# DLRM tower: array 2 read from SBUF by both of its products, with another order at the first four tile boundaries

## The chip, the core and the metric

The kernel runs on one core of one Trainium2 chip. Times are device microseconds of one execution, the median of several where that is said. Everything is float32. The engines are named as in the profile: PE (TensorE), DVE (VectorE), ACT (ScalarE), POOL (GpSimd), SP (SyncE, which here only issues transfers).

## The reference, cut to what matters

```python
e = stack([tbl_f[ids[:, f]] for f in range(39)], axis=1)      # (2048, 39, 32): 39 lookups per sample
conv1 = einsum('bid,bjd,ijk->bkd', e, e, W1)                   # (2048, 128, 32), all pairs of fields
hidden1, final1 = conv1[:, :64], conv1[:, 64:]
conv2 = einsum('bid,bjd,ijk->bkd', e, hidden1, W2)
z = concatenate([final1, conv2], axis=1).sum(axis=2)
h = relu(concatenate([z, dense_ctx], 1) @ W_top1 + b_top1)     # 208 -> 512
h = relu(h @ W_top2 + b_top2)                                  # -> 256
y = h @ W_top3                                                 # -> 1
```

## The kernel before, in words

**Tiles.** The batch of 2048 is cut into 16 tiles of 128 samples, a tile into four quarters. A step n runs from 0 to 63: tile t = n // 4, quarter q = n % 4.

**Gather.** POOL fetches the rows of the tables: 39 indirect DMAs for a tile, 624 in all (L267), each with its 128 row numbers read from `ids_sb`. They land in one of two buffers `x_rows`. Two semaphores tell of two parts of a tile's fields: part 0 (the first 20) and part 1 (the other 19).

**Through DRAM and back.** SP's queue is one list in a fixed order. `store_x(t, k)` waits for part k of tile t's gather and writes it to `x_fields` in DRAM, fields first. `wrap_x(t)` repeats the first fields behind the last one. `load_arrays(t, q)` then loads four arrays of 117 x 1024 for a quarter: each is three copies of the 39 fields, shifted by different offsets, so that a product of two arrays holds the products of 117 pairs of fields. Three sets of arrays take turns, so a load of step n waits until PE has summed the product that used that array three steps earlier. In the loop over quarters the next tile's `store_x(t + 1, 0)` stands ahead of the loads of quarter 2, and `wrap_x(t + 1)` and `store_x(t + 1, 1)` stand ahead of the loads of quarter 3 (`STORE_AT`): the loads of step 4t + 3 are issued only when tile t + 1 is wholly gathered.

**Products.** DVE makes seven products for a step (`PRODUCTS`, `multiply`, L298 and L307). Each entry is (first factor, second factor, target): the first factor is a copy in PSUM of array 0, 1 or 2 (`held_ps`, two buffers in turn), made by ACT (`hold`), and the second is read from SBUF. ACT also makes the squares (`square`, L373).

**Sums and grams.** PE multiplies each product with its weights into `hidden_ps` (L518, 16 matmuls a product). DVE transposes the result into `hx` (`turn_hidden`), and the tile's own rows likewise (`turn_x`, L281). PE then makes the gram products of the step before (L536), two per step, set behind products 3 and 6; ACT copies each out of PSUM (`take_gram`, into `gram_h` and `gram_x`), spreads rows of x into `x_diag` (`spread_x`), and the sums over fields (L546, L551) and the small tower follow one tile later (`z_step`, `top1_step`, `top2_step`, `y_step`).

**ACT's order.** ACT is one queue too, in the order written in its loop: in step n it holds array 2 of step n + 1, and arrays 0 and 1 and the squares of step n + 2, with the copies of the gram products of step n - 1 between or behind them. In quarter 1:

```python
hold(ahead, 2)
if t:
    take_z(t - 1)
hold(ahead + 1, 0)
square(ahead + 1)
take_gram(n - 1, 0)
hold(ahead + 1, 1)
take_gram(n - 1, 1)
```

A gram product on PE waits for the copy of the one before the last, so what ACT waits for in `hold` can hold PE up.

Of the kernel before, what the change touches and what calls it, by code (L numbers as in the profile page):

```python
# [10 lines left out]
FIELDS = 39  # L11
# [48 lines left out]

PRODUCTS = ((0, 3, 4), (0, None, 5), (0, 1, 1), (1, 3, 6), (1, 2, 2), (2, 0, 0), (2, 3, 3))
CHUNKS = len(PRODUCTS)
# [5 lines left out]
STORE_AT = (2, 3)  # L68
HELD = 3

# [52 lines left out]
def dlrm_tower(nc, dense_t, ids, tables, w1_pairs, w1_mirrored, w1_final, w2_pairs,  # L123
               w_top1, b_top1, w_top2, b_top2, w_top3, y):
    ctx = ExitStack()
    with ctx:
# [18 lines left out]

        ids_sb = [sb(f"ids_sb{p}", [TILE, FIELDS], I32) for p in range(2)]
        x_rows = [sb(f"x_rows{p}", [TILE, FIELDS * DIM]) for p in range(2)]
# [25 lines left out]
        consts = sem("consts_loaded")  # L173
        ids_loaded = [sem(f"ids_loaded{p}") for p in range(2)]
        gathered = [[sem(f"gathered{p}_part{k}") for k in range(len(PARTS))] for p in range(2)]
        stored = [[sem(f"x_stored{p}_part{k}") for k in range(len(PARTS))] for p in range(2)]
        wrapped = [sem(f"x_wrapped{p}") for p in range(2)]
# [27 lines left out]
        @block.sync  # L205
        def _(sp):
            def load_ids(t):
                sp.dma_start(ids_sb[t % 2][:], ids[t * TILE:(t + 1) * TILE, :]).then_inc(ids_loaded[t % 2], 16)

            def store_x(t, k):  # L210
                f, fields = PARTS[k]
                sp.wait_ge(gathered[t % 2][k], 16 * fields * (t // 2 + 1))
                for q in range(QUARTERS):
                    rows = x_rows[t % 2][q::QUARTERS, f * DIM:(f + fields) * DIM].rearrange("b (f d) -> b f d", d=DIM)
                    to = x_fields[t][f:f + fields, q * QCOLS:(q + 1) * QCOLS].rearrange("f (b d) -> b f d", d=DIM)
                    sp.dma_start(to, rows).then_inc(stored[t % 2][k], 16)  # L216

            def wrap_x(t):
                sp.wait_ge(stored[t % 2][0], STORED * (t // 2 + 1))
# [17 lines left out]
            for t in range(2):  # L237
                load_ids(t)
# [5 lines left out]
            load_ids(2)  # L244
# [12 lines left out]
        @block.gpsimd  # L257
        def _(pool):
            for t in range(TILES):
                p = t % 2  # L260
                if t >= 2:
                    pool.wait_ge(x_turned, t - 1)
                    for k in range(len(PARTS)):
                        pool.wait_ge(stored[p][k], STORED * (t // 2))
                pool.wait_ge(ids_loaded[p], 16 * (t // 2 + 1))
                for f in range(FIELDS):
                    pool.indirect_dma_start(  # L267
                        out=x_rows[p][:, f * DIM:(f + 1) * DIM], out_offset=None,
                        in_=tables[f], in_offset=bass.IndirectOffsetOnAxis(ap=ids_sb[p][:, f:f + 1], axis=0),
                    ).then_inc(gathered[p][int(f >= PARTS[1][0])], 16)  # L270

        @block.vector
        def _(dve):
# [11 lines left out]
            def multiply(n, c):  # L285
                psum_m, sbuf_m, into = PRODUCTS[c]
# [8 lines left out]
                factor = held_ps[(HELD * n + psum_m) % 2]  # L295
                if c == REST:
# [3 lines left out]
                    return  # L300
                if c < 5:
                    dve.wait_ge(loaded[n % SETS][sbuf_m], 16 * len(OFFSETS[sbuf_m]) * (n // SETS + 1))
                if c == REST + 1:
                    dve.wait_ge(products, CHUNKS * n + c)
                if into < HELD and into != psum_m and c < 5:
                    dve.wait_ge(held, HELD * n + into + 1)
# [22 lines left out]
            for n in range(TOTAL + LEAD):  # L329
                t, q = divmod(n, QUARTERS)  # L330
                turned = n - 1 - LEAD
                if n == TOTAL:
                    turn_hidden(turned)
                    break
                if q == 0:
                    turn_x(t)
                for c in range(CHUNKS):
                    multiply(n, c)
                    if c == HIDDEN_TURN_AT[q] and turned >= 0:
                        turn_hidden(turned)  # L340
# [6 lines left out]
        def _(act):  # L347
# [103 lines left out]
            for n in range(TOTAL):  # L451
                t, q = divmod(n, QUARTERS)
                ahead = n + LEAD
                if q == 0:
                    hold(ahead, 2)
                    spread_x(t, 0, (0, 1))
# [6 lines left out]
                elif q == 1:  # L463
                    hold(ahead, 2)
                    if t:
# [4 lines left out]
                    hold(ahead + 1, 1)  # L470
                    take_gram(n - 1, 1)
                elif q == 2:
                    hold(ahead, 2)
                    spread_x(t, 1, (0, 1))
# [8 lines left out]
                else:  # L483
                    hold(ahead, 2)
                    if t and t % PAIR == 0:
# [133 lines left out]
def lay_out(inputs):  # L619
# [21 lines left out]
    for f in range(FIELDS):  # L641
# [5 lines left out]
        .reshape(TILES, QUARTERS, GRAM_STEPS, SIDES, GBLOCKS, SGROUPS, FIELDS)  # L647
        .transpose(0, 3, 5, 2, 4, 1, 6).reshape(BATCH, FIELDS),
        "w1_pairs": pairs,
# [27 lines left out]
```

## Time and profile before

| | |
|---|---|
| median of 3 runs | 903.68 us (903.04 to 906.33) |
| the profiled execution, its own time | 906.93 us |
| its span | 904.8 us |
| mean granted TensorE clock | 0.962 of full speed |
| busy: PE, PE weight load | 750.9 us (83%), 512.6 us |
| busy: DVE, ACT, POOL | 609.6 us (67%), 615.5 us (68%), 589.8 us (65%) |
| DMA | 153.89 MB, mean 170 GB/s |

The span runs from the first to the last instruction of the execution. The busy share is an average over the whole span, and an engine at 65% can still set the pace if what separates its instructions can't be shortened. So what matters is which engine the others wait for in each stretch, and this is what the chain that ended last and the lists of waits tell.

### The profile page before, as it was taken

The page shows a single profiled execution, that of the slowest core. Times are in us where ns is not written, and L with a number is a line of the kernel's source. Part 1 is how long each engine was busy: PE and PEld are TensorE (multiplying, and loading weights), DVE is VectorE, ACT ScalarE, POOL GpSimd, SP SyncE. Part 2 cuts the span into 40 slices and gives each one's busy share as a digit, 9 for nine tenths or more (in the row PEclk, how much of TensorE's full clock was granted, in tenths as well). Part 3 has the DMA queues.
Part 4 walks back from the last instruction along what each step waited for, and adds up shares of the span by engine and source line. Part 5 has one row for each costly group of instructions (what it writes and reads, how often), then busy time and mean ns, then how long its engine had stood idle before and what let it go on. Part 6 is the DMA issues. An engine that isn't in the chain of part 4 may idle for free.

```text
span 904.8 us, 25667 instructions
## 1 busy us (share of the span) xinstructions
PE 750.9 (83%) x10784; PEld 512.6 (57%) x10784; DVE 609.6 (67%) x550; ACT 615.5 (68%) x1002; POOL 589.8 (65%) x628
## 2 busy tenths in 40 slices
PE   0005298796999899999998999989989999889977
PEld 0002156464675667676665767566757666656756
DVE  2016397685679587887687777966887778776720
ACT  0003386784789678888878777867877787867851
POOL 6777777777777777777777777777777777400000
PEclk9999689898999999999999999999999999989988
DMA  5257686887788778888888888877887788865500
GB/s 160 43 98 157 149 210 159 210 181 181 166 197 217 177 176 189 201 204 196 193 191 209 198 186 194 200 183 178 189 222 177 195 192 195 189 178 135 123 1 1
DMA packets 146790, 153.89 MB, mean 170 GB/s; under 512 B 105138, under 2 KB 116004, under 8 KB 146292
## 3 DMA queue, kind: packets, MB, share of 16 engines
q1 hardware_dynamic: 126436, 141.86, 62.9%
q0 software_dynamic: 19968, 10.26, 9.2%
q8 instruction: 85, 1.39, 0.7%
q14 instruction: 29, 0.24, 0.1%
q10 hardware_dynamic: 272, 0.14, 0.1%
HBM read 141.94 MB, written 15.47 MB: 174 GB/s over the span
## 4 chain that ended last, share of the span: by engine, by line
POOL 65%; issue 21%; PE 10%; DMA 1%; ACT 1%; SPq 1%; POOLq 0%; ACTq 0%
POOL x_rows L267 65%; PE hidden_ps L518 4%; PE aux_ps L536 2%; PE aux_ps L551 1%; PE aux_ps L576 1%; PE aux_ps L546 1%; SPq L216 1%; DMA array<-x_fields 1%; DMA x_rows<-in_tbl,ids_sb 0%; PE aux_ps L565 0%; ACT gram_x L349 0%; PE aux_ps L566 0%; ACT gram_h L349 0%; DMA ids_sb<-in_ids 0%; PE aux_ps L584 0%
## 5 line engine op out<-in xcount | busy, mean ns | idle before, releaser
L267 POOL DMA_INDIRECT x_rows<-in_tbl,ids_sb x624 | 589.6, 945 | 192.5 <-issue 189.9
L307 DVE TENSOR_TENSOR array<-held_ps,array 117x1024 f32<-117x1024 f32 x256 | 302.0, 1214 | 50.6 <-ACT held_ps L349 44.7
L349 ACT ACTIVATE held_ps<-array 117x1024 f32<-117x1024 f32 x192 | 196.2, 1022 | 157.7 <-DMA array<-x_fields 149.3
L518 PE MATMUL hidden_ps<-pairs,w_pair 117*32 117x256 f32 (+1 forms) x3072 | 206.3, 399 | 72.3 <-DVE pairs L307 67.2
L518 PE MATMUL hidden_ps<-array,w_pair 117*32 117x256 f32 x4096 | 248.8, 383 | 1.0 <-issue 1.0
L307 DVE TENSOR_TENSOR pairs<-held_ps,array 117x1024 f32<-117x1024 f32 x128 | 154.5, 1207 | 125.4 <-DMA array<-x_fields 85.2
L536 PE MATMUL aux_ps<-x_diag,hx 64*128 64x80 f32 x2048 | 149.9, 288 | 65.9 <-ACT gram_x L349 42.4
L536 PEld LDWEIGHTS aux_ps<-x_diag,hx 64*128 64x128 f32 x2048 | 130.2, 195 | 120.6 <-ACT gram_x L349 56.0
L518 PEld LDWEIGHTS hidden_ps<-array,w_pair 117*32 117x32 f32 x4096 | 126.0, 110 | 87.4 <-issue 6.6
L518 PEld LDWEIGHTS hidden_ps<-pairs,w_pair 117*32 117x32 f32 (+1 forms) x3072 | 96.3, 114 | 139.6 <-issue 83.5
L349 ACT ACTIVATE gram_h<-aux_ps 64x320 f32<-64x320 f32 x256 | 110.2, 430 | 38.7 <-PE aux_ps L536 31.7
L349 ACT ACTIVATE gram_x<-aux_ps 64x320 f32<-64x320 f32 x256 | 111.0, 433 | 3.0
L349 ACT ACTIVATE x_diag<-hx 32x640 f32<-32x640 f32 x128 | 102.0, 797 | 2.3
L298 DVE TENSOR_TENSOR pairs<-held_ps,array 39x1024 f32<-39x1024 f32 x64 | 77.8, 1216 | 31.8 <-DMA array<-x_fields 29.6
L551 PE MATMUL aux_ps<-gram_h,w_second 128*128 128x128 f32 x640 | 76.0, 278 | 0.0
L551 PEld LDWEIGHTS aux_ps<-gram_h,w_second 128*128 128x128 f32 x640 | 73.0, 192 | 2.9 <-issue 2.9
L373 ACT ACTIVATE pairs<-array 39x1024 f32<-39x1024 f32 x64 | 67.1, 1048 | 0.8
L281 DVE STREAM_TRANSPOSE hx<-x_rows 128x1248 f32<-128x1248 f32 x16 | 37.8, 2364 | 38.6 <-DMA x_rows<-in_tbl,ids_sb 38.6
L315 DVE STREAM_TRANSPOSE hx<-hidden_ps 128x512 f32<-128x512 f32 x64 | 45.2, 706 | 8.9 <-PE hidden_ps L518 8.9
L546 PE MATMUL aux_ps<-gram_x,w_final 128*64 128x128 f32 x640 | 40.6, 284 | 4.7 <-ACT gram_x L349 4.0
L546 PEld LDWEIGHTS aux_ps<-gram_x,w_final 128*64 128x64 f32 x640 | 37.0, 142 | 11.6 <-ACT gram_x L349 10.5
L418 ACT ACTIVATE top<-aux_ps,bias 128x256 f32<-128x256 f32 x48 | 20.1, 472 | 23.7 <-PE aux_ps L576 12.4
(23 smaller groups left out, 158.7 us busy)
## 6 DMA issues: line engine op xcount, KB each, us to landing
array<-x_fields SPq DMA_DIRECT2D x768, 156.0 KB
x_rows<-in_tbl,ids_sb POOLq DMA_INDIRECT x624
x_fields<-x_rows SPq DMA_DIRECT2D x64, 80.0 KB
x_fields<-x_fields SPq DMA_DIRECT2D x16, 320.0 KB
x_fields<-x_rows SPq DMA_DIRECT2D x64, 76.0 KB
w_second<-in_w_pairs SPq DMA_DIRECT2D x1, 1280.0 KB
w_final<-in_w_final SPq DMA_DIRECT2D x1, 640.0 KB
wt<-in_w_top SPq DMA_DIRECT2D x1, 512.0 KB
```

Of the source, the lines that this page charges most:

```text
L267: pool.indirect_dma_start(out=x_rows[p][:, f * DIM:(f + 1) * DIM], out_offset=None, in_=tables[f], in_offset=bass.IndirectOffsetOnAxis(ap= ...
L281: nc.vector.transpose(hx[p][:, :, HID:HID + FIELDS].rearrange("p (q l) f -> p f l q", q=QUARTERS), x_rows[p][:].rearrange("p (f l q) -> p ...
L298: nc.vector.tensor_tensor(bufs[into][0:FIELDS, :], factor[0:FIELDS, :], bufs[1][SHIFTED:SHIFTED + FIELDS, :], ALU.mult).then_inc(products, 1)
L307: nc.vector.tensor_tensor(bufs[into][0:rows, :], factor[0:rows, :], bufs[sbuf_m][0:rows, :], ALU.mult).then_inc(products, 1)
L315: nc.vector.transpose(out, hidden_ps[n % 2][:].rearrange("p (h l d) -> p h l d", h=KHALVES, d=DIM))\
L349: return nc.scalar.activation(out, in_, ACT.Copy)
L373: nc.scalar.activation(bufs[PRODUCTS[REST][2]][SHIFTED:SHIFTED + FIELDS, :], bufs[0][0:FIELDS, :], ACT.Square).then_inc(squared, 1)
L418: last = nc.scalar.activation(out[:, m, :], bank[:, k * WIDE:(k + 1) * WIDE], ACT.Relu, bias=bias[:, m:m + 1])
L518: last = nc.tensor.matmul(hidden_ps[n % 2][KTILE * g:KTILE * (g + 1), h * half:(h + 1) * half], w_pair[0:rows, c, h * KTILE:(h + 1) * KTIL ...
L536: last = nc.tensor.matmul(aux_ps[r][:, k * GCOLS:(k + 1) * GCOLS], hx[t % 2][rows, block, :], x_diag[rows, block, :, :, :].rearrange("p g ...
L546: last = nc.tensor.matmul(bank[HID * half:HID * (half + 1), 0:TILE], w_final[:, f, :], gram_x[:, f, :], start=f < 2, stop=f >= HALF_F - 2)
L551: last = nc.tensor.matmul(bank[:, 0:TILE], w_second[:, f, :], gram_h[:, f, :], start=f == 0, stop=f == HALF_F - 1)
```

## The change

1. **Array 2 is no longer held.** `HELD` falls from 3 to 2: ACT copies arrays 0 and 1 alone, and `hold(ahead, 2)` goes from each quarter. The products (2, 0, 0) and (2, 3, 3) take array 2 from SBUF as their first factor, and their second factor is in SBUF as before. The product (1, 2, 2), which overwrites array 2, goes behind them, to the end.
2. **Other order at the boundaries of tiles 0 to 3** (`GATHER_BOUND = 4`). For these, SP puts `wrap_x(t + 1)` and `store_x(t + 1, 1)` behind the loads of quarter 3. ACT takes the gram products ahead of the holds in quarters 2 and 3. In quarter 0 of tiles 1 to 4 DVE does `turn_hidden` ahead of `turn_x`. From tile 4 on the order is the one of before.
3. **Row numbers.** They lie in one tile `ids_sb` of 128 x 624, loaded by two DMAs at the start (tile 0's, then all the others'), in place of one DMA a tile.
4. **Semaphores of the stores.** Part 1 has one for each quarter, so the loads of a quarter wait for that quarter's store alone.

```diff
-PRODUCTS = ((0, 3, 4), (0, None, 5), (0, 1, 1), (1, 3, 6), (1, 2, 2), (2, 0, 0), (2, 3, 3))
+PRODUCTS = ((0, 3, 4), (0, None, 5), (0, 1, 1), (1, 3, 6), (2, 0, 0), (2, 3, 3), (1, 2, 2))
-HELD = 3
+GATHER_BOUND = 4
+HELD = 2
-        ids_sb = [sb(f"ids_sb{p}", [TILE, FIELDS], I32) for p in range(2)]
+        ids_sb = sb("ids_sb", [TILE, TILES * FIELDS], I32)
...
             def load_arrays(t, q):
                 n = t * QUARTERS + q
+                sp.wait_ge(stored_once[t % 2][q], 16 * (t // 2 + 1))
                 if q == 0:
-                    sp.wait_ge(stored[t % 2][1], STORED * (t // 2 + 1))
...
             for t in range(TILES):
                 for q in range(QUARTERS):
-                    if q == STORE_AT[0] and t + 1 < TILES:
-                        store_x(t + 1, 0)
-                    if q == STORE_AT[1] and t + 1 < TILES:
-                        wrap_x(t + 1)
-                        store_x(t + 1, 1)
-                        if t + 3 < TILES:
-                            load_ids(t + 3)
+                    if t + 1 < TILES:
+                        if q == STORE_AT[0]:
+                            store_x(t + 1, 0)
+                        if q == STORE_AT[1] and t >= GATHER_BOUND:
+                            wrap_x(t + 1)
+                            store_x(t + 1, 1)
                     load_arrays(t, q)
+                if t + 1 < TILES and t < GATHER_BOUND:
+                    wrap_x(t + 1)
+                    store_x(t + 1, 1)
...
             def multiply(n, c):
-                if c == 0 or PRODUCTS[c - 1][0] != psum_m:
-                    dve.wait_ge(held, HELD * n + psum_m + 1)
+                if first < HELD:
+                    dve.wait_ge(held, HELD * n + first + 1)
+                    factor = held_ps[first]
+                else:
+                    dve.wait_ge(loaded[n % SETS][first], 16 * len(OFFSETS[first]) * (n // SETS + 1))
+                    factor = bufs[first]
...
+                gather_bound = q == 0 and 0 < t <= GATHER_BOUND
+                if gather_bound:
+                    turn_hidden(turned)
                 if q == 0:
                     turn_x(t)
...
                 elif q == 1:
-                    hold(ahead, 2)
...
+                elif q == 3 and t < GATHER_BOUND:
+                    if t and t % PAIR == 0:
+                        take_top2(t - 1)
+                        take_y(t - 1)
+                    take_gram(n - 1, 0)
+                    take_gram(n - 1, 1)
+                    hold(ahead + 1, 0)
+                    square(ahead + 1)
+                    hold(ahead + 1, 1)
```

## Rows read from the trace of the kernel before

**Rows 1.** The chain that ended last: shares of the span by engine.
```profile
POOL 65%; issue 21%; PE 10%; DMA 1%; ACT 1%; SPq 1%; POOLq 0%; ACTq 0%
```

**Rows 2.** POOL's gathers: duration ns min/median/max, first and last start; what they waited for.
```profile
L267 POOL DMA_INDIRECT x_rows<-in_tbl,ids_sb x624: 940/944/1332, 3.0 to 781.6; - x156
...
  issue: 189.9, 623
```

**Rows 3.** SP's queue: whom it waited for, us in total, times, longest.
```profile
SPq L216 <- DMA x_rows<-in_tbl,ids_sb: 127.2, 17, 22.2
```

**Rows 4.** The chain, 781 to 806 us: start us, us, what.
```profile
781.59 4.44 DMA x_rows<-in_tbl,ids_sb
786.05 0.60 SPq L216
...
789.03 3.03 SPq L216
...
792.10 1.26 SPq L233
...
793.82 5.16 DMA array<-x_fields
799.00 1.03 ACT held_ps L349
...
802.94 2.00 PE aux_ps L536 x16
804.94 1.42 PE hidden_ps L518 x9
```

**Rows 5.** Stretches of the span: us, busy of each engine, clock, DMA share, GB/s.
```profile
67.00:200.00 133.00, 95.24 (x1423) 61.19 (x1425) 93.08 (x84) 85.67 (x128) 100.51 (x107) 0.88 0.79 181
600.00:782.00 182.00, 171.46 (x2516) 115.57 (x2516) 139.31 (x126) 143.13 (x233) 137.49 (x147) 0.98 0.83 191
799.00:873.00 74.00, 70.89 (x1012) 47.34 (x1006) 48.09 (x44) 55.26 (x94) 0.00 (x0) 0.95 0.45 118
```

**Rows 6.** SP's timeline at the boundary to tile 14: start us, us.
```profile
739.84 2.65 SPq L216 DMA_DIRECT2D x_fields<-x_rows  x4
```

**Rows 7.** Timeline, POOL and DVE near 14, 308 and 750 us: start us, us.
```profile
14.27 0.63 DVE L328 TENSOR_TENSOR w_pair<-w_pair,gram_h 117x448 f32<-117x448 f32 x1 [6.68 <-DMA bias<-in_b_top]
14.38 1.33 POOL L267 DMA_INDIRECT x_rows<-in_tbl,ids_sb  x1 [0.30 <-issue]
16.02 0.94 POOL L267 DMA_INDIRECT x_rows<-in_tbl,ids_sb  x1 [0.30 <-issue]
308.15 0.26 DVE L321 TENSOR_TENSOR z_ctx<-z_ctx,z_odd 64x128 f32<-64x128 f32 x1
308.19 1.04 POOL L267 DMA_INDIRECT x_rows<-in_tbl,ids_sb  x1 [0.30 <-issue]
309.54 0.94 POOL L267 DMA_INDIRECT x_rows<-in_tbl,ids_sb  x1 [0.30 <-issue]
750.36 0.94 POOL L267 DMA_INDIRECT x_rows<-in_tbl,ids_sb  x1 [0.30 <-issue]
750.42 0.26 DVE L321 TENSOR_TENSOR z_ctx<-z_ctx,z_odd 64x128 f32<-64x128 f32 x1
```

**Rows 8.** DVE's groups in 0 to 783 us: count | busy, mean ns | idle before.
```profile
L307 DVE TENSOR_TENSOR array<-held_ps,array 117x1024 f32<-117x1024 f32 x232 | 273.7, 1214 | 42.1 <-ACT held_ps L349 36.7 <-issue 0.4
L298 DVE TENSOR_TENSOR pairs<-held_ps,array 39x1024 f32<-39x1024 f32 x58 | 70.5, 1216 | 30.1 <-DMA array<-x_fields 28.1 <-PE hidden_ps L518 1.1
```

**Rows 9.** DVE's timeline: three products one behind the other.
```profile
72.46 3.49 DVE L307 TENSOR_TENSOR array<-held_ps,array 117x1024 f32<-117x1024 f32 x3
```

**Rows 10.** The page's group of ACT's holds.
```profile
L349 ACT ACTIVATE held_ps<-array 117x1024 f32<-117x1024 f32 x192 | 196.2, 1022 | 157.7 <-DMA array<-x_fields 149.3
```

**Rows 11.** PE's timeline at the boundaries to tiles 2 and 3.
```profile
166.44 2.00 PE L536 MATMUL aux_ps<-x_diag,hx 64*128 64x80 f32 x16 [5.35 <-ACT gram_x L349]
217.02 1.79 PE L536 MATMUL aux_ps<-x_diag,hx 64*128 64x80 f32 x14 [6.84 <-ACT gram_x L349]
```

More of the change, by code:

```diff
@@ L173, in dlrm_tower @@
         consts = sem("consts_loaded")
-        ids_loaded = [sem(f"ids_loaded{p}") for p in range(2)]
+        ids_loaded = [sem("first_ids_loaded"), sem("other_ids_loaded")]
         gathered = [[sem(f"gathered{p}_part{k}") for k in range(len(PARTS))] for p in range(2)]
-        stored = [[sem(f"x_stored{p}_part{k}") for k in range(len(PARTS))] for p in range(2)]
+        stored = [sem(f"x_twice_stored{p}") for p in range(2)]
+        stored_once = [[sem(f"x_once_stored{p}_{q}") for q in range(QUARTERS)] for p in range(2)]
         wrapped = [sem(f"x_wrapped{p}") for p in range(2)]
@@ L215, in store_x @@
                     to = x_fields[t][f:f + fields, q * QCOLS:(q + 1) * QCOLS].rearrange("f (b d) -> b f d", d=DIM)
-                    sp.dma_start(to, rows).then_inc(stored[t % 2][k], 16)
+                    sp.dma_start(to, rows).then_inc(stored_once[t % 2][q] if k else stored[t % 2], 16)
             def wrap_x(t):
-                sp.wait_ge(stored[t % 2][0], STORED * (t // 2 + 1))
+                sp.wait_ge(stored[t % 2], STORED * (t // 2 + 1))
                 sp.dma_start(x_fields[t][FIELDS:XROWS, :].rearrange("f (q c) -> (f q) c", q=QUARTERS),
@@ L235, in load_arrays @@
                           .then_inc(loaded[n % SETS][m], 16)
-            for t in range(2):
-                load_ids(t)
+            for part, cols in enumerate((slice(0, FIELDS), slice(FIELDS, TILES * FIELDS))):
+                sp.dma_start(ids_sb[:, cols], ids[:, cols]).then_inc(ids_loaded[part], 16)
             for dst, src in CONSTS:
@@ L262, in _ @@
                     pool.wait_ge(x_turned, t - 1)
-                    for k in range(len(PARTS)):
-                        pool.wait_ge(stored[p][k], STORED * (t // 2))
-                pool.wait_ge(ids_loaded[p], 16 * (t // 2 + 1))
+                    pool.wait_ge(stored[p], STORED * (t // 2))
+                    for q in range(QUARTERS):
+                        pool.wait_ge(stored_once[p][q], 16 * (t // 2))
+                pool.wait_ge(ids_loaded[int(t > 0)], 16)
                 for f in range(FIELDS):
@@ L285, in multiply @@
             def multiply(n, c):
-                psum_m, sbuf_m, into = PRODUCTS[c]
+                first, sbuf_m, into = PRODUCTS[c]
                 rows = product_rows(c)
                 bufs = pairs[n % SETS]
-                if c == 0 or PRODUCTS[c - 1][0] != psum_m:
-                    dve.wait_ge(held, HELD * n + psum_m + 1)
+                if first < HELD:
[4 more added lines that the diff above has]
+                    factor = bufs[first]
                 if into >= ARRAYS and n >= SETS:
@@ L294, in multiply @@
                     dve.wait_ge(squared, n + 1)
-                factor = held_ps[(HELD * n + psum_m) % 2]
                 if c == REST:
@@ L300, in multiply @@
                     return
-                if c < 5:
-                    dve.wait_ge(loaded[n % SETS][sbuf_m], 16 * len(OFFSETS[sbuf_m]) * (n // SETS + 1))
+                dve.wait_ge(loaded[n % SETS][sbuf_m], 16 * len(OFFSETS[sbuf_m]) * (n // SETS + 1))
                 if c == REST + 1:
                     dve.wait_ge(products, CHUNKS * n + c)
-                if into < HELD and into != psum_m and c < 5:
                     dve.wait_ge(held, HELD * n + into + 1)
@@ L338, in _ @@
                     multiply(n, c)
-                    if c == HIDDEN_TURN_AT[q] and turned >= 0:
+                    if c == HIDDEN_TURN_AT[q] and turned >= 0 and not gather_bound:
                         turn_hidden(turned)
@@ L463, in _ @@
                 elif q == 1:
-                    hold(ahead, 2)
                     if t:
@@ L471, in _ @@
                     take_gram(n - 1, 1)
+                elif q == 2 and t < GATHER_BOUND:
+                    spread_x(t, 1, (0, 1))
+                    if t and t % PAIR == 0:
+                        take_top1(t - 1)
+                    take_gram(n - 1, 0)
+                    take_gram(n - 1, 1)
+                    spread_x(t, 1, (2, 3))
+                    hold(ahead + 1, 0)
+                    square(ahead + 1)
+                    hold(ahead + 1, 1)
+                elif q == 3 and t < GATHER_BOUND:
+                    if t and t % PAIR == 0:
+                        take_top2(t - 1)
+                        take_y(t - 1)
+                    take_gram(n - 1, 0)
+                    take_gram(n - 1, 1)
+                    hold(ahead + 1, 0)
+                    square(ahead + 1)
+                    hold(ahead + 1, 1)
                 elif q == 2:
-                    hold(ahead, 2)
                     spread_x(t, 1, (0, 1))
@@ L483, in _ @@
                 else:
-                    hold(ahead, 2)
                     if t and t % PAIR == 0:
```

7 lines of the change are left out of this document (2 added, 5 removed).

## The prediction

> **What bounds the kernel now.** I read the busy shares first, then the chain that ended last, because PE is the busiest engine (83%) and the chain does not go through it: it is POOL and the issue time between POOL's instructions for 86% of the span, and PE for 10% [rows 1]. POOL's own instructions explain this. It issues 624 indirect DMAs of 0.944 us, the first at 3.0 and the last at 781.6 us, and it waited for nothing but issue time [rows 2]. That is one in (781.6 - 3.0) / 623 = 1.250 us, or 48.7 us for a tile of 39. Nothing shortens it, and whatever makes one of these instructions longer moves all that follow.
>
> The next question is whether the rest waits for the gathers or only runs beside them. SP waited 127.2 us for gathered rows [rows 3]. The chain at the last boundary shows the coupling [rows 4]: the last gather (start 781.59) lands at 786.03, SP stores it at 786.05, and loads step 59's arrays from 792.10; array 0 has landed at 799.00 and ACT's `hold(59, 0)` starts at that instant. Behind this hold in ACT's queue stand the copies of the gram product, and PE's next gram product starts at 802.94, step 58's sums at 804.94. From there PE is busy for 70.89 of 74 us [rows 5] and the tail of small steps ends the span at 904.8. So the end is the last gather's start + 17.4 us (to the landing of array 0) + 105.8 us (904.8 - 799.0), and the last part is PE's work, dense.
>
> PE has a little room otherwise: between 600 and 782 us it is busy 171.46 of 182 us, DVE 139.31 [rows 5]. The kernel is bound by POOL, with PE 6% behind it.
>
> **The change, part by part.**
>
> *The 64 holds of array 2.* They cost ACT 1.02 us each, 65 us together [rows 10]. ACT's idle time is 157.7 us ahead of its holds, nearly all of it waiting for arrays [rows 10], and no ACT work stands on the chain but what follows the landing at 799.0. Removing them is worth 0 us at the end: what hides it is the gather.
>
> *Two products of a step with both factors in SBUF.* For DVE itself I take no change. The trace has no 1024-wide product from SBUF alone. The nearest is the weight sum (117 x 448, both inputs in SBUF): 0.63 us [rows 7], and 576 more elements at the rate between it and the 128-wide sum of 0.26 us, 0.37/320 us an element, would give 1.29 us; the products now take 1.21 us and follow each other in (3.49 - 1.21) / 2 = 1.14 us [rows 8, 9]. An extra 0.08 us on 128 products is 10 us of DVE, and DVE is idle 43 of the 182 us in the stretch above [rows 5]. Hidden; 0 us, at most 0 to 1 us in the tail.
>
> For POOL it is another matter, and this decides the forecast. The kernel has two kinds of DVE instruction with both inputs in SBUF, the weight sum (once) and `sum_z1` (16 times). When the weight sum ran from 14.27 to 14.90, POOL's gather that started at 14.38 took 1.33 us instead of 0.94, and the next one started 1.64 us later instead of 1.25. When a `sum_z1` ran from 308.15 to 308.41, the gather that started at 308.19 took 1.04 us [rows 7]. These two are the longest of all 624. Both end 0.82 us after the DVE instruction did (15.71 and 14.90; 309.23 and 308.41). The case at 750 us shows the other side: there the gather started 0.06 us before the DVE instruction and took its usual 0.94 [rows 7]. So a gather that starts while DVE runs an instruction with two SBUF inputs waits until 0.94 - 0.82 = 0.12 us before that instruction's end, and one that has started is left alone. Hundreds of gathers that started under products with a PSUM factor took 0.94 [rows 2, 8].
>
> The Trainium skill says the same of the port ("SBUF — State Buffer", SBUF: two separate sides): VectorE and GpSimd share a port pair, held as an exclusive lock for a whole instruction, which a DVE instruction with two SBUF inputs takes against a GpSimd one that reads SBUF. By its figure a blocked operation is free about 115 ns after DVE's end. The two rows agree on who waits; whether DVE in turn waits for the whole GpSimd instruction, as that rule reads, is weighed as rival 3.
>
> Now the sum. The products (2, 0, 0) and (2, 3, 3) become the fifth and sixth of a step and follow each other directly, except in quarter 2, where a `turn_hidden` of 0.7 us stands between them. POOL starts a gather every 1.25 us at a moment that has nothing to do with DVE's. Take the first product from 0 to 1.21 and the second from 1.14 to 2.35.
> - First product: a start at u between 0 and 1.09 is held for 1.09 - u. On average 1.09^2 / (2 x 1.25) = 0.48 us.
> - Second product, if POOL gets in between: a gather held by the first ends at 1.21 + 0.82 = 2.03, the next starts at 2.33, 0.02 us before the second product ends: no wait. Only if the first product met no start (u from 1.14 to 1.25, chance 0.09) does the second one hold it, for about 1.04 us: 0.09 us. Together 0.57 us for a pair.
> - Quarter 2: the second product runs from about 1.85 to 3.06, the next gather starts at 2.34 and waits to 2.94: 0.60 us in the 87% of cases where the first held it, and some 0.5 us in the rest: 0.48 + 0.52 + 0.07 = 1.07 us.
> - A tile: 3 x 0.57 + 1.07 = 2.8 us. Of the 64 steps 58 have their products before the last gather has ended [rows 8], 14.5 tiles: 40.6 us.
>
> The other bound for the same term is that POOL gets no gap between two products that overlap by 0.07 us. Then every pair holds one start from u to 2.23, 2.23 - 0.62 = 1.6 us; a tile is 3 x 1.6 + 1.07 = 5.9 us and the sum 85 us. I take the first, because the gather has been asking for a microsecond when the first product ends, and because both rows show the release to within 0.01 us, as from a hand-over and not from a poll.
>
> *The boundaries of tiles 0 to 3.* There step 4t + 3's loads no longer wait for the next gather, and gram copies no longer stand behind holds that wait. Such waits cost PE 5.35 and 6.84 us at the boundaries to tiles 2 and 3 [rows 11], and the stretch from 67 to 200 us has PE busy 95 of 133 [rows 5]. The compute will run ahead of where it was by perhaps 10 us in tiles 1 to 4. None of it reaches the end: POOL does not wait for compute before [rows 2], so its gathers come no earlier, and from tile 4 on the order of SP and ACT is that of the last boundary, where everything after 786 us hangs on the last gather [rows 4]. 0 us.
>
> *Row numbers and semaphores.* 14 fewer DMAs of SP, which has waits to spare [rows 3]. Part 1's per-quarter semaphore could let step 60's loads go earlier, but PE reaches step 60 long after. At the last boundary the stores took 6.01 us (786.05 to 792.06), four of them, where the boundary before shows 2.65 [rows 4, 6]. With gathers 5% slower, loads pile up less in front of it; I take 2 of these 3.4 us back.
>
> **The sum.** Span 904.8 + 40.6 - 2 = 943.4 us. The median of the runs (903.7) is 1.1 us under this execution's span, so 942 us.
>
> **The rivals.**
> 1. *POOL is held through both products* (the upper bound above): 904.8 + 85 - 2 - 1.1 = 987 us. For it: one product starts 0.07 us before the last has ended [rows 9]. Against it: the sharp release in both rows.
> 2. *Not slower: the two long gathers don't carry over.* The held time may not scale with the width of the instruction, for instance if DVE keeps the port only while it starts. It decides from a delay under 4.5 / 58 = 0.08 us a pair, since 4.5 us is 0.5% of the time and about what a measurement of this kernel can tell from no change. Then the gathers end at 782.5 as before and the time is 904.8 - 2 - 1.1 = 902 us, 899 to 905. Against it: the 0.63 us instruction held the gather for 0.39 us and the 0.26 us one for 0.10, in each case exactly to its end less 0.12 [rows 7].
> 3. *DVE waits for POOL too, instruction by instruction.* A product then starts at the end of a gather, the next gather 0.30 us later waits 1.21 - 0.12 - 0.30 = 0.79 us, and this twice in a step: 58 x 1.58 = 92 us, 993 us. This is what the exclusive lock of the Trainium skill ("SBUF — State Buffer", SBUF: two separate sides) comes to, if read for both sides. Against it: the `sum_z1` that started 0.06 us into a gather of 0.94 ran its usual 0.26 us at once [rows 7].
> 4. *The early boundaries do reach the end.* The waits of PE at the first boundaries fall away, 16 us with those not shown as rows, and the time is 888 us. This needs the last boundary to be bound by backlog on PE and not by the gather; PE did end step 57 at 800.0, 1 us after the landing at 799.0, so it is near, but its next gram product waited for ACT [rows 4].
>
> **How the numbers follow.** The forecast (POOL held, and let in between) 0.55, with 930 to 955 as its own range: 0.45 to 0.9 us a pair. Rival 1: 0.24. Rival 2: 0.08. Rival 3: 0.04. Rival 4: 0.04. The remaining 0.05 is a held time of the right kind but smaller, 0.1 to 0.4 us a pair (906 to 926 us). The range that leaves out no more than 2 in 10 must take in the forecast and rival 1: 924 to 990 us. Faster by over 0.5%: 0.04, rival 4 alone. Within 0.5%: 0.08. Slower: 0.88.
>
> **What would show it.** Right: gathers longer than 0.95 us, about one or two in each step until POOL's end, each ending 0.82 us after a product with two SBUF factors; POOL's last gather at 782 + 41 = 823 us; POOL's busy time up by 41 us to 631; the stretch from the last gather's start to the end still 121 to 123 us; the tail from the landing of step 59's array 0 still 106 us. SP's wait for gathered rows grows, PE's busy share falls to about 80% with its busy time the same. Rival 1 shows gathers of up to 3.1 us and a last gather near 867. Rival 2 shows no gather above 1.1 us. Rival 3 shows products of 1.6 us or gaps in front of them. Wrong altogether would be a last gather at 782 with an end well before 899, or POOL waiting for something other than issue.

## The result and the profile after

The changed kernel takes 936.83 us (median of 4 runs, 936.15 to 937.53), the one before 904.36 us (median of 4). The ratio is 1.0362 with a 95% interval of 1.034 to 1.0385: 3.6% slower. The forecast was 942 us, with a range of 924 to 990.

The first view to open is again the chain that ended last, shares of the span by engine. Here it is after the change:

```profile
POOL 67%; issue 20%; PE 10%; ACT 1%; DMA 1%; POOLq 0%; SPq 0%; ACTq 0%
```

It has the shape of [rows 1]: the end still hangs on POOL's gathers. What changed is how long they take. POOL's instructions after the change (duration ns min/median/max, first and last start), what they waited for, and the page's group with the mean:

```profile
L269 POOL DMA_INDIRECT x_rows<-in_tbl,ids_sb x624: 940/944/1996, 2.9 to 818.3; - x156
...
  issue: 189.9, 623
L269 POOL DMA_INDIRECT x_rows<-in_tbl,ids_sb x624 | 626.5, 1004 | 192.4 <-issue 189.9
```

Beside [rows 2]: the median is the same 944 ns, POOL still waits for nothing but issue time, but the longest instruction is 1996 ns and the last one starts at 818.3 us instead of 781.6. So a minority of long instructions moved the end of the gathers by 36.7 us. Counted from the trace, 85 of the 624 are lengthened (955 ns or more), by 37.5 us in sum. Of these, 67 wait for one of the new products (35.8 us), 13 for a small `sum_z1` (1.0 us) and one for the sum of the weights at the start (0.45 us): the instructions with two SBUF inputs. The other four have no such instruction beside them (0.2 us in sum, most of it at the very first gather).

One of them beside DVE's timeline (start us, us; DVE's row holds two products):

```profile
269.08 2.34 DVE L310 TENSOR_TENSOR array<-array 117x1024 f32<-117x1024 f32 x2
269.21 1.89 POOL L269 DMA_INDIRECT x_rows<-in_tbl,ids_sb  x1 [0.31 <-issue]
271.41 0.94 POOL L269 DMA_INDIRECT x_rows<-in_tbl,ids_sb  x1 [0.30 <-issue]
```

The reader is to see three things. The gather starts 0.13 us into the first of the two products with both factors in SBUF, and ends at 271.10, which is 0.82 us after that product's end (it starts at 269.08 and takes 1.2 us, so it ends near 270.28), as the two long gathers of the kernel before did [rows 7]. It does not wait for the second product, which runs to 271.42: POOL gets in between. And its successor starts at 271.41, just as the second product ends, and takes its usual 0.94 us.

Then the chain from the last gather on (start us, us, what), to be read beside [rows 4]:

```profile
818.35 2.45 DMA x_rows<-in_tbl,ids_sb
820.81 0.59 SPq L216
...
822.82 0.64 SPq L216
...
824.55 5.09 DMA array<-x_fields
829.66 1.03 ACT held_ps L355
...
833.61 2.00 PE aux_ps L557 x16
```

From the last gather's start to the hold of step 59 it is 11.3 us (before 17.4), and from the hold to the end of the span at 935.6 us 105.9 us (before 105.8). The three parts account for the whole difference of the spans: 36.8 - 6.1 + 0.1 = 30.8 = 935.6 - 904.8.

ACT shed the 64 holds, and DVE's new kind of product costs it what the old one did. Groups after the change (busy us, mean ns, idle before):

```profile
L355 ACT ACTIVATE held_ps<-array 117x1024 f32<-117x1024 f32 x128 | 130.7, 1021 | 158.2 <-DMA array<-x_fields 157.1
L310 DVE TENSOR_TENSOR array<-array 117x1024 f32<-117x1024 f32 x128 | 150.8, 1208 | 0.0
```

65.5 us less of ACT's work [rows 10] turned into nothing: ACT's idle time ahead of its holds is the same 158 us. The product from SBUF alone takes 1208 ns against 1214 with a factor in PSUM [rows 8].

### The profile page after: what moved, and what is told of

It is laid out like the page before. It is cut to its first block, busy times and chain, and to the rows that moved or that the text cites. A ratio compares the mean times of both kernels' runs of the same rounds, so it can differ in the third digit from the quotient of the medians.

```text
span 935.6 us, 25716 instructions
## 1 busy us (share of the span) xinstructions
PE 767.4 (82%) x10784; PEld 520.9 (56%) x10784; DVE 607.3 (65%) x550; ACT 552.4 (59%) x938; POOL 626.7 (67%) x628
## 4 chain that ended last, share of the span: by engine, by line
POOL 67%; issue 20%; PE 10%; ACT 1%; DMA 1%; POOLq 0%; SPq 0%; ACTq 0%
POOL x_rows L269 67%; PE hidden_ps L539 4%; PE aux_ps L557 2%; PE aux_ps L572 1%; PE aux_ps L597 1%; PE aux_ps L567 1%; DMA array<-x_fields 1%; PE aux_ps L586 0%; ACT gram_x L355 0%; PE aux_ps L587 0%; ACT gram_h L355 0%; SPq L216 0%; DMA x_rows<-in_tbl,ids_sb 0%; POOLq L128 0%; PE aux_ps L605 0%
## 5 line engine op out<-in xcount | busy, mean ns | idle before, releaser
L269 POOL DMA_INDIRECT x_rows<-in_tbl,ids_sb x624 | 626.5, 1004 | 192.4 <-issue 189.9
L539 PE MATMUL hidden_ps<-pairs,w_pair 117*32 117x256 f32 (+1 forms) x3072 | 209.7, 405 | 67.2 <-DVE pairs L310 65.7
L539 PE MATMUL hidden_ps<-array,w_pair 117*32 117x256 f32 x4096 | 258.3, 395 | 0.1
L557 PE MATMUL aux_ps<-x_diag,hx 64*128 64x80 f32 x2048 | 153.5, 293 | 91.2 <-ACT gram_x L355 51.2
L355 ACT ACTIVATE held_ps<-array 117x1024 f32<-117x1024 f32 x128 | 130.7, 1021 | 158.2 <-DMA array<-x_fields 157.1
L557 PEld LDWEIGHTS aux_ps<-x_diag,hx 64*128 64x128 f32 x2048 | 133.5, 199 | 145.8 <-ACT gram_x L355 59.7
L539 PEld LDWEIGHTS hidden_ps<-array,w_pair 117*32 117x32 f32 x4096 | 129.4, 114 | 93.6 <-issue 15.9
L310 DVE TENSOR_TENSOR array<-held_ps,array 117x1024 f32<-117x1024 f32 x128 | 156.1, 1219 | 32.1 <-ACT held_ps L355 22.7
L310 DVE TENSOR_TENSOR array<-array 117x1024 f32<-117x1024 f32 x128 | 150.8, 1208 | 0.0
```

Source lines behind the costliest of these rows:

```text
L269: pool.indirect_dma_start(out=x_rows[p][:, f * DIM:(f + 1) * DIM], out_offset=None, in_=tables[f], in_offset=bass.IndirectOffsetOnAxis(ap= ...
L310: nc.vector.tensor_tensor(bufs[into][0:rows, :], factor[0:rows, :], bufs[sbuf_m][0:rows, :], ALU.mult).then_inc(products, 1)
L355: return nc.scalar.activation(out, in_, ACT.Copy)
L539: last = nc.tensor.matmul(hidden_ps[n % 2][KTILE * g:KTILE * (g + 1), h * half:(h + 1) * half], w_pair[0:rows, c, h * KTILE:(h + 1) * KTIL ...
L557: last = nc.tensor.matmul(aux_ps[r][:, k * GCOLS:(k + 1) * GCOLS], hx[t % 2][rows, block, :], x_diag[rows, block, :, :, :].rearrange("p g ...
```

## The experiments

Every kernel was timed beside the kernel before on the same chip; the ratio is to it. "Held" sums are the lengthening of gathers over 944 ns, counted from the trace.

**1. The parts apart.** First all of the change but the array 2 part: `HELD` stays 3, the products keep their old order, and `hold(ahead, 2)` stands in each quarter (in quarter 3 of tiles 0 to 3 behind the gram copies).

```diff
-PRODUCTS = (..., (1, 3, 6), (2, 0, 0), (2, 3, 3), (1, 2, 2))
-HELD = 2
+PRODUCTS = (..., (1, 3, 6), (1, 2, 2), (2, 0, 0), (2, 3, 3))
+HELD = 3
```

> All of the change but its first part: array 2 is copied to PSUM again and the products stand in their old order; the boundaries of tiles 0 to 3, the one tile of row numbers and the semaphores are those of the change. Theory (the whole loss is POOL's gathers held by products with two SBUF factors, and the early boundaries don't reach the end): no gather longer than 1.35 us, last gather starts at 781.6 us, time 898 to 906 us, the same as before. Rival A (the row numbers in one wide tile, or the new order, make part of the loss): gathers start later than 1.250 us apart on average, or the time is over 908. Rival B (the early boundaries reach the end): 888 us.

Measured: 903.76 us, ratio 0.9996 (0.9975 to 1.0017). The last gather starts at 781.3 us, the longest takes 1235 ns. Parts 2 to 4 of the change are worth nothing, as forecast; rivals A and B fall.

Then the array 2 part alone, on the kernel before:

```diff
-PRODUCTS = (..., (1, 3, 6), (1, 2, 2), (2, 0, 0), (2, 3, 3))
-HELD = 3
+PRODUCTS = (..., (1, 3, 6), (2, 0, 0), (2, 3, 3), (1, 2, 2))
+HELD = 2
...
-                    hold(ahead, 2)
```

> The first part alone on the kernel before: array 2 not held, its two products read both factors from SBUF and stand fifth and sixth; order at the boundaries, row numbers and semaphores as before. Theory: the last gather starts at 816 to 821 us, some 85 gathers are held, 36 us in sum, the time is 935 to 941 us. Rival (the boundaries hide or add part): more than 1% away from the 936.8 us of the whole change.

Measured: 938.85 us, ratio 1.0381 (1.0343 to 1.0418); 83 gathers lengthened, 35.4 us in sum.

```profile
L267 POOL DMA_INDIRECT x_rows<-in_tbl,ids_sb x624: 940/947/1992, 2.9 to 817.1; - x156
```

This part alone is the whole loss. One more run keeps the new order of the products but leaves array 2 in PSUM, since order and SBUF factor changed together:

```diff
-PRODUCTS = (..., (1, 3, 6), (1, 2, 2), (2, 0, 0), (2, 3, 3))
+PRODUCTS = (..., (1, 3, 6), (2, 0, 0), (2, 3, 3), (1, 2, 2))
```

> The kernel before with the new order of the products alone: (2, 0, 0), (2, 3, 3), (1, 2, 2) at the end, array 2 still copied to PSUM and still the first factor of its two products. Theory (the second SBUF input is the cause, not the order): POOL's gathers stay at 0.94 us, the last starts at 781.6 us, the time is 900 to 912 us; the upper end allows for ACT, whose copy of array 0 for the next step now waits for the last product of a step. Rival (the order of the products or the later release of array 2 is what slows): 925 us or more.

Measured: 907.99 us, ratio 1.0028 (1.001 to 1.0046); the last gather at 781.0 us.

```profile
L267 POOL DMA_INDIRECT x_rows<-in_tbl,ids_sb x624 | 589.1, 944 | 192.4 <-issue 189.9
```

The gathers are untouched, so the second SBUF factor is the cause and not the order. The order itself costs 0.3%; what it costs was not followed up, but in this run only 28% of the chain is POOL and 32% is PE.

**2. The beat.** The forecast said that of two adjacent products the second costs almost nothing, because a held gather restarts POOL's beat at a place where its successor falls just behind the second product. If so, the same two products with one PSUM product between them must cost twice as much:

```diff
-PRODUCTS = (..., (1, 3, 6), (2, 0, 0), (2, 3, 3), (1, 2, 2))
+PRODUCTS = (..., (2, 0, 0), (1, 3, 6), (2, 3, 3), (1, 2, 2))
```

> The whole change, with one PSUM product, (1, 3, 6), moved between the two SBUF products: order (2, 0, 0), (1, 3, 6), (2, 3, 3), (1, 2, 2). Same instructions, same widths. Theory (a gather held by the first product restarts POOL's beat at its end: the next one starts 1.12 us later, which lies just behind an adjacent second product but inside one that starts 2.28 us after the first): in quarters 0, 1 and 3 the second product now holds a gather nearly every time, for about 1.0 us, and in quarter 2 for 0.5 us; 0.41 + 1.0 and 0.41 + 0.5 us a pair make 5.1 us a tile, 75 us in all against 37, so the time is about 975 us (960 to 985) and the last gather starts near 857. Rival (each SBUF product costs POOL the same 0.41 us by chance, wherever it stands): 48 us in all, 948 us. Rival (adjacent products are worse, as POOL finds no gap): under 937 us.

Measured: 974.13 us, ratio 1.0766 (1.0708 to 1.0824). POOL's and DVE's timelines in one step (start us, us):

```profile
411.87 1.18 DVE L310 TENSOR_TENSOR array<-array 117x1024 f32<-117x1024 f32 x1
412.51 1.36 POOL L269 DMA_INDIRECT x_rows<-in_tbl,ids_sb  x1 [0.30 <-issue]
412.97 1.21 DVE L310 TENSOR_TENSOR pairs<-held_ps,array 117x1024 f32<-117x1024 f32 x1
414.11 1.21 DVE L310 TENSOR_TENSOR array<-array 117x1024 f32<-117x1024 f32 x1
414.18 1.96 POOL L269 DMA_INDIRECT x_rows<-in_tbl,ids_sb  x1 [0.31 <-issue]
```

The first gather ends at 413.87, 0.82 us after the first product (413.05). Its successor starts 0.30 us later, at 414.18, only 0.07 us into the second product, and pays nearly all of it. The second product holds 1.00, 0.98 and 1.00 us a step in quarters 0, 1 and 3, and 0.37 in quarter 2, where a transpose stands between them too; the sum is 77 us, and the last gather starts at 858.6 us. Both rivals fall.

**3. More of them.** The first product of a step, (0, 3, 4), reads array 0 from SBUF too, where it stands:

```diff
+                if c == 0:
...
+                    factor = bufs[first]
```

> The whole change, and the first product of each step, (0, 3, 4), reads array 0 from SBUF as well (array 0 is still held for the others). A third product with two SBUF factors, with three PSUM products between it and the pair. Theory: it holds 0.41 us of gather a step as the first of a pair does, 59 x 0.41 = 24 us more: last gather near 842 us, time 955 to 967 us. Rival (the loss is a price of the pair or of array 2's part alone, or it saturates): under 945 us.

Measured: 975.31 us, ratio 1.0792 (1.0744 to 1.084); the last gather at 852.2 us, 71.2 us held. Only the place of one factor has changed here, as array 0 is still copied, and 55 gathers now wait for this product. A third product costs more, but this is above the 955 to 967 us that the theory gave. The trace shows where I erred: the new product holds 0.67, 0.80, 0.58 and 0.33 us in the four quarters, not 0.41 (two gathers, shown below, left out). Its start isn't random to POOL's beat. Where a step follows the last at once, it starts some 3.4 us after the pair of the step before began, and that pair's held gather has its successors at 2.33 and 3.58 us, the latter inside it. The step's own pair still costs about 0.55 us.

The two gathers left out are the longest of all runs, 2.16 and 2.15 us, longer than one product can make them. The first of them (start us, us):

```profile
157.15 0.27 DVE L327 TENSOR_TENSOR z_ctx<-z_ctx,z_odd 64x128 f32<-64x128 f32 x1
157.22 2.16 POOL L269 DMA_INDIRECT x_rows<-in_tbl,ids_sb  x1 [0.30 <-issue]
157.34 1.21 DVE L313 TENSOR_TENSOR pairs<-array 117x1024 f32<-117x1024 f32 x1
```

The gather started under `sum_z1`, and the new product followed with the usual overlap of 0.07 us. The gather ended at 159.38, which is 0.82 us after the end of the product and not of the sum. So POOL was not let in between these two, in neither of the two cases where a gather met them, though it was between two products. Why they differ is open.

The same three products side by side, (0, 3, 4) placed directly ahead of the pair:

```diff
-PRODUCTS = ((0, 3, 4), (0, None, 5), (0, 1, 1), (1, 3, 6), (2, 0, 0), (2, 3, 3), (1, 2, 2))
+PRODUCTS = ((1, 3, 6), (0, None, 5), (0, 1, 1), (0, 3, 4), (2, 0, 0), (2, 3, 3), (1, 2, 2))
...
+                if c == 3:
...
+                    factor = bufs[first]
```

> The whole change, with (0, 3, 4) reading array 0 from SBUF too, and placed directly ahead of the pair, so that three SBUF products follow each other without a gap: order (1, 3, 6), rest, (0, 1, 1), (0, 3, 4), (2, 0, 0), (2, 3, 3), (1, 2, 2). Theory (POOL's beat: the start after a held one comes 2.33 us after the first product's start, free if nothing follows the second product, inside a third one): 0.41 + 0.1 + 1.0 us a step in quarters 0, 1 and 3 and 1.0 us in quarter 2, 78 us in all, 978 us, like the run with the two products apart. Rival (a run of adjacent products costs POOL only at its first, as in the pair): 40 us in all, under 945 us.

Measured: 982.64 us, ratio 1.0875 (1.0838 to 1.0912); 77.6 us held, the last gather at 858.4 us. The third of three holds 0.95, 0.95 and 0.87 us a step in quarters 0, 1 and 3, the second 0.07, 0.07 and 0.15. One step, the second DVE row being the second and third product:

```profile
300.52 1.18 DVE L313 TENSOR_TENSOR pairs<-array 117x1024 f32<-117x1024 f32 x1
301.15 1.37 POOL L269 DMA_INDIRECT x_rows<-in_tbl,ids_sb  x1 [0.30 <-issue]
301.62 2.35 DVE L313 TENSOR_TENSOR array<-array 117x1024 f32<-117x1024 f32 x2
302.82 1.96 POOL L269 DMA_INDIRECT x_rows<-in_tbl,ids_sb  x1 [0.30 <-issue]
```

So what a product costs is set by where it stands to the last held gather. The time is a little above what POOL explains (858.4 + 117 = 975, against a span of 977.7). DVE also waited 263 us, the start of the kernel included, for ACT's copy of array 1, which the first product of a step now needs; that this makes the difference was not shown.

**4. Shorter instructions.** Each SBUF product is issued as two instructions of 512 columns, with the waits on DVE's own products that this needs:

```diff
+                parts = 2 if first >= HELD else 1
...
+                for k in range(parts):
+                    cols = slice(k * QCOLS // parts, (k + 1) * QCOLS // parts)
+                    last = nc.vector.tensor_tensor(bufs[into][0:rows, cols], factor[0:rows, cols], ...)
+                last.then_inc(products, 1)
```

> The whole change, but each of the two SBUF products is issued as two instructions of 512 columns. Same data, same sums; DVE also waits for its own earlier products ahead of them. Theory (a gather is held to 0.12 us before the end of the one instruction that runs when it starts, so the held time goes with the width of an instruction): an instruction of about 0.68 us holds 0.56 us at most, a start that was held once finds its next start 1.25 us later beside the windows again, and the mean is 0.3 us a step: 18 us of held gathers in place of 36, no gather held by more than 0.6 us, time 914 to 926 us. Rival (POOL waits until DVE has no more two-SBUF work queued, or pays a fixed price for each such instruction): 937 us or more.

Measured: 914.59 us, ratio 1.0107 (1.0076 to 1.0137). POOL's and DVE's groups:

```profile
L269 POOL DMA_INDIRECT x_rows<-in_tbl,ids_sb x624 | 602.9, 966 | 192.5 <-issue 189.9
L317 DVE TENSOR_TENSOR array<-array 117x512 f32<-117x512 f32 x256 | 161.5, 686 | 0.0
```

The same data cost POOL 13.9 us instead of 37.5, no gather is lengthened by more than 0.52 us, and the last starts at 795.0. POOL gets in between the halves too, and the held time goes with the width of the one that runs. The theory had 18 us of held gathers and 914 to 926 us.

**5. The boundaries.** Parts 2 to 4 were worth nothing in tiles 0 to 3. With the new order at all boundaries (`GATHER_BOUND = TILES`), once with array 2 held in PSUM and once in SBUF:

> Parts 2 to 4 of the change with the new order at all 15 boundaries in place of the first four, array 2 copied to PSUM. Theory A (read from the last boundary: step 59 no longer waits for the last gather, so only steps 60 to 63 and the tail stand behind it): last gather at 781.6 us, about 17 us to the first hold of step 60, 42 us of PE and 34 us of tail: 875 us. Theory B (the new order makes a boundary slower than the gather, as tiles 1 to 4 of the run of the boundaries alone suggest, 113.4 to 278.3 us for three of them, 55 us each): 15 boundaries at 55 us end near 980 us, and POOL waits for x_turned.

> The whole change with the new order at all 15 boundaries. Theory A: last gather near 818 us, 11 us to the hold, 42 us of PE, 34 us of tail: 905 to 912 us. Theory B (tiles 1 to 4 of the changed kernel took 53.8 us each): about 955 us.

Measured: 996.63 us, ratio 1.101 (1.0987 to 1.1033), and 948.93 us, ratio 1.0475 (1.0441 to 1.0508). Theory A falls in both. Theory B comes near: it gave about 980 and 955 us, and in the first run POOL did wait for `turn_x`, 54.1 us in all. The chain of the second runs mostly through PE, and through POOL for 14% only:

```profile
PE 59%; POOL 14%; issue 11%; DVE 7%; ACT 7%; DMA 1%; DVEq 0%; SPq 0%; POOLq 0%; ACTq 0%
```

Here dropping the copies of array 2 (with the order of the products, which changed too) does pay: 949 us against 997. DVE's waits for ACT's copies fall from 213 to 143 us; whether these waits make the whole difference was not taken apart. So the copies are worth 0 us where the gather hides them, and not in every order.

The new order has two halves, SP's and ACT's (with DVE's). They were taken apart in two runs. In the first, the kernel before gets SP's half alone, at all boundaries:

```diff
-                    if q == STORE_AT[1] and t + 1 < TILES:
-                        wrap_x(t + 1)
-                        store_x(t + 1, 1)
-                        if t + 3 < TILES:
-                            load_ids(t + 3)
                     load_arrays(t, q)
+                if t + 1 < TILES:
+                    wrap_x(t + 1)
+                    store_x(t + 1, 1)
+                    if t + 3 < TILES:
+                        load_ids(t + 3)
```

> The kernel before with one move: at all 15 boundaries SP puts the next tile's wrap and second store behind the loads of quarter 3. The orders of ACT and DVE, the copy of array 2 and the order of the products are those of before. Theory (in the two runs with the new order everywhere it was ACT's new order that cost, since the holds then stand behind gram copies that wait for PE): this kernel is no slower than before, 896 to 908 us, and 4 us faster at best, since PE ended step 57 at 800.0 and began step 58 at 804.9. Rival (the store behind loads that wait for PE delays the next tile at every boundary): 940 us or more.

The other is the whole change, with the new orders of ACT and DVE at all boundaries and SP's order of before at all:

> The whole change with the new orders of ACT and DVE at all 15 boundaries, while SP keeps the order of before at all of them. Theory (ACT's order costs): 945 to 955 us, as with all of the new order everywhere (949 us). Rival (SP's order costs): 937 us or less, as the whole change.

Measured: SP's half alone takes 891.61 us, ratio 0.9876 (0.986 to 0.9893); ACT's and DVE's half takes 961.17 us, ratio 1.065 (1.0632 to 1.0668), above the 945 to 955 us of its theory and 24 us above the whole change. The first is 1.2% faster than the kernel before, the fastest kernel of this study, and by more than the 4 us that I allowed. Its gathers and its last boundary in the chain:

```profile
L267 POOL DMA_INDIRECT x_rows<-in_tbl,ids_sb x624: 940/944/1077, 2.9 to 780.9; - x156
...
780.89 7.54 DMA x_rows<-in_tbl,ids_sb
788.45 0.61 SPq L216
...
796.82 5.54 DMA array<-x_fields
```

and its stretch from 782 to 858 us (PE, weight load, DVE, ACT, POOL busy, clock):

```profile
782.00:858.00 76.00, 74.70 (x1098) 50.86 (x1096) 51.86 (x49) 55.76 (x96) 0.00 (x0) 1.00 0.46 126
```

POOL sets the pace as before. But step 59 is loaded without the last gather, so what stands behind the gather is less: from its last start to the end of the span it is 889.4 - 780.9 = 108.5 us instead of 123.2. The tile that lost its wait for the gather keeps PE at work meanwhile.

SP's half helps on top of the other one as well: with both the ratio is 1.0475, with ACT's and DVE's alone 1.065.

In the second, ACT's copies of array 0 and 1 stand behind gram copies that wait for PE, and DVE waits for ACT; its waits (us in total, times, longest), which were 31.7 and 36.0 us in the kernel before:

```profile
ACT gram_h L352 <- PE aux_ps L554: 170.6, 89, 3.8
...
DVE pairs L307 <- ACT held_ps L352: 92.5, 49, 3.9
```

Which of ACT's and DVE's moves costs most was not separated.

**6. A gram copy ahead of the hold.** The 2.97 us that PE waited at the last boundary of the kernel before, taken by itself: in quarter 1, one of ACT's gram copies goes ahead of each hold.

```diff
+                    take_gram(n - 1, 0)
                     hold(ahead + 1, 0)
                     square(ahead + 1)
-                    take_gram(n - 1, 0)
-                    hold(ahead + 1, 1)
                     take_gram(n - 1, 1)
+                    hold(ahead + 1, 1)
```

> The kernel before, with one edit: in quarter 1 ACT copies the gram products of the step before ahead of the holds of the step after next. At the last boundary PE's gram product waited 2.97 us for a copy that stood behind the hold of step 59. Theory (this wait lies on the path at the end): 3 to 4 us less at the last boundary, 900 us, POOL as before. Rival (the gram copies go early and the hold then waits for PE's gram product, so that DVE starts later): 904 us or more.

Measured: 908.33 us, ratio 1.0027 (1.0009 to 1.0045). The theory falls. Its chain, shares of the span by engine:

```profile
PE 50%; POOL 24%; issue 11%; ACT 9%; DVE 3%; DMA 2%; SPq 1%; DVEq 0%; POOLq 0%; ACTq 0%
```

It has left POOL's gathers. Around their end it runs along PE, dense to 808 us, then over ACT's gram copies, a hold (810.01 us) and the product behind it. So PE's own work and the holds make a second path of nearly the length of POOL's, and nothing is gained by taking one wait off it.

## Why the prediction was right, step by step

**The bound.** Right. POOL's beat sets the pace before and after, and the path behind the last gather is the one named: the hold of step 59, then 105.9 us of mostly dense PE (forecast 106).

**The holds at 0 us, DVE at 0 us.** Right: ACT's idle time did not change, and the SBUF product takes 1208 ns. My upper estimate of 1.29 us for it, from the 448- and 128-wide sums, was too high.

**The held gathers, 40.6 us.** Right in mechanism and 10% too large. Measured 36.7 us of the last start. By its terms, from the trace: the first product of a pair holds 0.41 us on average (forecast 0.48), an adjacent second one 0.12 (0.09), the second one in quarter 2 0.48 (0.59). The 67 gathers held by products make 35.8 us of the forecast's 40.6. What was mis-sized is above all the first term (0.07 us in 58 steps, 4 us), which took POOL's starts to be random to DVE's. With 58 starts the difference may be chance; that the starts need not be random is shown by the run with a third product. One small term was missing: `sum_z1` held one gather in the kernel before and holds 13 now, 1.0 us. And one reading of the rows was wrong: the second longest of the 624 gathers before was not the one under `sum_z1` (1.04 us) but the first of all, at 3.0 us, with 1.08 us and no instruction with two SBUF inputs beside it. It takes 1.08 us in every run, and the argument does not need it.

**From the last gather to the hold, 2 us less.** Too small: it was 6.1 us less (17.4 to 11.3). The stores took 2.65 us instead of 6.01 as I reckoned might be, but I took back only part of it, and the last gather itself landed after 2.45 us instead of 4.44. In the kernel before SP issued the loads of step 58 and the wrap until 785.9 us, right ahead of these stores; after the change it had been done with them since 812.2, 8.6 us ahead of the stores. That the transfers pile up less for this reason is my reading; no run shows it by itself.

**The early boundaries at 0 us.** Right, shown by 903.76 us for them alone. That the compute would run ahead in tiles 1 to 4 held only at first: in the run of the boundaries alone tile 1's `turn_x` came 10 us earlier (113.3 against 123.5 us), tile 4's 1.3 us later (278.2 against 276.9). But the reason was incomplete: I took the wait of step 59's loads for the last gather as given, and the run with SP's order alone shows 12 us in it (903.4 to 891.6).

**Median against span.** Forecast 1.1 us below the span, measured 1.2 above it (936.8 and 935.6); with the two sizes above it makes up the 5 us between forecast and result: -3.9 - 4.1 + 0.1 + 2.3 = -5.6, from 942.3 to 936.7.

**The other signs.** POOL's busy time is 626.7 us (forecast 631), and the last gather starts at 818.3 us (823). From that start to the end it is 117.3 us and not 121 to 123, for the reasons given above. PE's busy time was to stay the same and its share to fall to 80%; it rose from 750.9 to 767.4 us (82%), at a mean granted clock of 0.942 in place of 0.962. The stretch from the hold to the end is as long as before all the same.

**The rivals.** Rival 1 (no gap between two products) falls for the pair: no gather is lengthened by more than 1.05 us, and three products in a row give the pattern of the beat. What it feared does happen between `sum_z1` and a product, twice in the run with a third product. Rival 2 falls with the result. Rival 3 falls on DVE's side: 53 of its 128 products started while a gather that was not held was under way, they took 1.18 to 1.25 us, and DVE did not idle ahead of them. By the exclusive lock of the Trainium skill ("SBUF — State Buffer", SBUF: two separate sides) whichever of the two starts first keeps the pair for its whole instruction: the trace agrees for the gather that comes second, and does not agree for the product that comes second. The Trainium skill puts the release at about 115 ns after VectorE's end ("SBUF — State Buffer", the same section). The trace does not bear this out for the gathers: a held one ends 0.82 us after the product, 0.12 us less than its own 0.94 us. A product that starts 0.01 us into a gather no longer holds it, so the whole gather seems to lie behind the release, and this would be 0.12 us before the product's end. That is worked out from the ends; no run shows the release itself. Rival 4 falls as stated, for tiles 0 to 3.

## What to carry to other kernels

When one engine's steady beat sets the end, ask of every edit on another engine whether it can lengthen an instruction of the first, before asking what it saves. Here 65 us of copies on an engine with slack were bought with 37 us on the one without, because GpSimd's indirect DMAs wait for a VectorE instruction with two SBUF inputs that runs when they start. What a saving is worth also depends on the order: with the new order at all boundaries the same copies were worth dropping (949 us against 997). If such instructions can't be avoided beside a gather, make them short and don't set them one beat apart; and look for queue entries that tie the work of one tile to the gather of the next.

## What the runs showed of the hardware

- An indirect DMA that starts under a VectorE instruction with two SBUF inputs, over 0.12 us before its end, is held, and ends 0.82 us after that instruction (all 81 held ones of the changed kernel, to within 0.01 us); one that has started is not touched. It gets in between two products that overlap by 0.07 us in the profile. It did not between a 0.27 us sum and a product behind it (2 cases of 2).
- The held time of a periodic engine is a matter of phase: the same two products cost 37 us adjacent, 77 us with one product between them, and 14 us cut in halves.
- A float32 product of 117 x 1024 on VectorE takes 1.21 us, whether its first factor is in PSUM or in SBUF.
